# An AdaLN block with a state-space mixer on eight cores: the first loads put in another order, LayerNorm cut by tile, h held in halves, ScalarE's tables placed by hand, and all orders of work written anew

## The chip, the cores and the metric

The kernel runs on one Trainium2 chip with 8 cores. Each core works on half of one of four sequences, and no core waits for another. The time is the device time of the slowest core, in microseconds (us). A core has TensorE (PE in the rows; PEld is its weight load), VectorE (DVE), ScalarE (ACT), GpSimd (POOL) and SyncE (SP), which here only issues DMA transfers. TensorE runs at one of two clocks, 1.2 or 2.4 GHz; the profile gives the mean that was granted as a share of the higher one.

## What is computed

Shapes: x is 4 x 512 x 512, c is 4 x 512, everything f32.

```
mod = silu(c) @ wmod             -> sa, ca, ga, sb, cb, gb   (six rows of 512 per sequence)
ga, gb: sign kept, magnitude at least 0.25
h = layernorm(x) * (1 + ca) + sa
proj = h @ in_proj_w.T           -> gate (8192), xBC (8192 + 2048), dt (128)
xBC = silu(causal conv of 4 taps over time, per channel, + bias)
dt = softplus(dt + dt_bias);  dA = -exp(A_log) * dt;  cum = cumsum(dA)
y = state-space scan over 128 heads of 64, 8 groups share B and C (128 wide), + D * x
g = y * silu(gate), RMS-normalised within each of the 8 groups, * norm_w
x = x + ga * (g @ out_w.T)
h = layernorm(x) * (1 + cb) + sb
x = x + gb * (h @ W_base.T + b_base + LoRA of the 2 best of 8 experts, by a router on h)
```

## The kernel before

A core has 512 columns of time: two tiles of 128 that come ahead of its half (the prefix, of which only the state is needed; it is zeroed by a factor on cores that own the first half) and its own two tiles. Each f16 product is made of three matmuls, high by high, high by low and low by high, so that each weight and each activation is first split into an f16 "hi" (ScalarE, `split_hi`) and the f16 rest "lo" (VectorE, `split_lo`).

The work goes by the eight groups of heads, g = 0 to 7. For each group there are ten blocks of 128 channels, A.g.0 (B), A.g.1 (C) and A.g.2 to A.g.9 (x). For each, TensorE makes the product (`project`), ScalarE the first tap of the convolution out of PSUM (`tap0`), VectorE the other three (`tap`, line 1423), and ScalarE the silu. Then come transposes (`b_transposes` TB, `prefix_transposes` TP, `own_transposes` TO), the products with the step sizes (`prefix_x`, `x_dt`, `x_skip`, `x_weighted` on VectorE), the states (`prefix_state` PS, `tile_state` TS), the decays (`load_decay`, `mask` on GpSimd, `decay`: 16 exponentials on ScalarE for a tile, `weigh` on VectorE), `scores` SC, `intra` and `inter` IN, the gate (`gate` G, `gate_silu`), `g_transposes` TG and `out_product` with `accumulate`. T = 2g and 2g + 1 are the two own tiles of group g; a last index of 0 or 1 is the half of the heads.

Ahead of the groups stand the modulation (`weighted(r, k)` multiplies a 1 MB row r of wmod by silu(c), `first_columns` sums it over partitions, `first_shift_scale` reads the sums), LayerNorm (`stats`, `ln_scale` on GpSimd, `normalize`, `turn_x`), h (`prefix_h`, `own_h`, `h_head`, `h_rest`) and the chain of dt (`dt_product`, `dt_biased`, `dt_exp`, `dt_log`, `dt_inverse`, `dt_sums`, `decays_of_dt`, `dt_weights`, then `lay_columns`). Behind the groups stand the mixing of x (`mixed`), a second LayerNorm, the router and the base product (`ffn_...`).

Nothing is scheduled at run time. Each engine has its own list of calls, written out, and each call waits on semaphores. Weights come in 512 KB pieces into five buffers `raw` in the order of the table PIECES: piece i is loaded once piece i - 5 has been split. PSUM has eight banks: three for projections and gates, taken in turn by the table PROJ, two for transposes and scores (XFILL), one for the states (SFILL), one for `intra`, one for `out_product`. Before a fill, TensorE waits until the reader of the fill that held the same bank has ended: three entries back in PROJ, two in XFILL (`claim_proj`, `claim_x`). A bank with scores SC.T comes free only once both halves of `weigh(T, ...)` have read it.

ScalarE's function tables are loaded before a call whose function is in none of the loaded ones; the compiler puts such a load in (ACT_TABLE_LOAD in the rows). There are 40 in the program. The five of the dt chain stand at lines 1060 to 1075, with a return to silu between.

## Time and profile before

| | us |
|---|---|
| median of 3 runs | 612.14 |
| lowest, highest of the runs | 610.11, 691.26 |
| profiled execution, its own time | 614.82 |
| its span on the slowest core (core 2) | 613.0 |
| spans of the other cores | 599.5 to 606.6 |
| PE, DVE, ACT, POOL busy | 556.0, 554.8, 461.2, 282.8 |

The span runs from the first to the last instruction of a core; 1.8 us of the execution's own time lie around it. The highest of the three runs was a disturbed one. Busy shares of 91% for two engines at once say that neither can be much emptier; they don't say where the idle time is. The matmuls' ends are modelled and overlap, so the start times of their rows, not their lengths, give their rate.

### The profile page before, as it was taken

How to read it: one execution, taken by the hardware profiler on the slowest of the kernel's cores; microseconds unless marked ns; L12 is line 12 of the kernel's file. 1: busy time of each engine (PE TensorE's matmuls, PEld its weight loads, DVE VectorE, ACT ScalarE, POOL GpSimd, SP SyncE). 2: the span in 40 equal slices, each digit the busy share in tenths (PEclk: the TensorE clock that was granted, in tenths of full speed). 3: DMA queues.
4: the chain of work that ended last, by engine and by line, in shares of the span. 5: the costliest groups of instructions: out<-in, count | busy, mean ns of one | idle time of the engine just before them, and what ended most of it. 6: DMA issues, size and time to landing. Idle time of an engine off the chain costs nothing.

```text
span 613.0 us, 9728 instructions; the slowest of 8 cores (599.5 to 613.0 us)
## 1 busy us (share of the span) xinstructions
PE 556.0 (91%) x3217; PEld 293.2 (48%) x3217; DVE 554.8 (91%) x789; ACT 461.2 (75%) x838; POOL 282.8 (46%) x222
## 2 busy tenths in 40 slices
PE   0778989999999999999999999999999899978877
PEld 0533535555455545545555555555454455534443
DVE  4889988999999999999999999999998999996753
ACT  0597987689977997699778986897769969593420
POOL 1001348425555266515662666245652685435830
PEclk9788989999999999999999999999999999986978
DMA  8855442364453254334544525343724442632200
GB/s 237 218 169 142 143 137 70 108 236 113 164 163 110 83 175 144 120 137 138 171 138 140 138 104 173 137 138 126 217 77 167 142 145 92 206 127 80 70 1 34
DMA packets 24369, 83.18 MB, mean 136 GB/s; under 512 B 3072, under 2 KB 3584, under 8 KB 24320
## 3 DMA queue, kind: packets, MB, share of 16 engines
q1 hardware_dynamic: 24032, 82.56, 42.6%
q8 instruction: 26, 0.43, 0.3%
q14 instruction: 23, 0.19, 0.1%
q10 hardware_dynamic: 288, 0.00, 0.0%
HBM read 81.90 MB, written 0.66 MB: 135 GB/s over the span
## 4 chain that ended last, share of the span: by engine, by line
PE 47%; DVE 27%; issue 12%; ACT 10%; DMA 3%; SPq 0%; DVEq 0%; ACTq 0%; POOL 0%; POOLq 0%
PE bank L447 11%; PE bank L449 11%; PE bank L448 11%; DVE z L1423 6%; DVE wo_lo L1415 5%; DMA raw<-in_w 3%; DVE wx_lo L1415 3%; PE bank L568 3%; ACT wo_hi L942 2%; DVE dec L1466 2%; PE bank L533 2%; DVE xpre L1430 2%; PE bank L587 2%; PE bank L673 1%; PE bank L554 1%
## 5 line engine op out<-in xcount | busy, mean ns | idle before, releaser
L1423 DVE SCALAR_TENSOR_TENSOR z<-bank,conv_c,z 128x511 f32<-128x511 f32 (+3 forms) x240 | 168.2, 715 | 7.9 <-ACT z L951 6.2
L447 PE MATMUL bank<-hT_hi,wx_hi 128*128 128x512 f16 (+1 forms) x320 | 119.6, 374 | 5.2 <-DVE z L1423 4.9
L449 PE MATMUL bank<-hT_hi,wx_lo 128*128 128x512 f16 (+1 forms) x320 | 119.5, 373 | 0.0
L448 PE MATMUL bank<-hT_lo,wx_hi 128*128 128x512 f16 (+1 forms) x320 | 119.4, 373 | 0.0
L951 ACT ACTIVATE z<-bank,conv_c 128x512 f32<-128x512 f32 x80 | 60.2, 755 | 58.8 <-PE bank L449 58.8
L2278 POOL TENSOR_TENSOR s_lo<-dec,s_hi 128x1024 f16<-128x1024 f32 x32 | 74.8, 2337 | 49.7 <-ACT s_hi L1013 49.7
L2260 POOL TENSOR_TENSOR x_lo<-xdt,x_hi 128x512 f16<-128x512 f32 x32 | 41.5, 1298 | 96.4 <-ACT x_hi L989 96.3
L1006 ACT ACTIVATE dec<-dec,cols 128x128 f32<-128x128 f32 x256 | 76.9, 389 | 0.2
L2285 POOL TENSOR_TENSOR g_sb<-g_sb,yin 128x512 f32<-128x512 f32 x32 | 44.3, 1386 | 52.5 <-DVE yin L1473 35.7
L2266 POOL TENSOR_SCALAR_AFFINE_SELECT dec<-dec 128x1024 f32<-128x1024 f32 x32 | 36.0, 1132 | 62.3 <-DMA dec<-cum_dram 60.9
L1415 DVE SCALAR_TENSOR_TENSOR wo_lo<-raw,nw,wo_hi 128x512 f16<-128x512 f32 x64 | 56.8, 928 | 6.0 <-ACT wo_hi L942 6.0
L1415 DVE SCALAR_TENSOR_TENSOR wx_lo<-raw,wx_hi 128x1024 f16<-128x1024 f32 x40 | 55.3, 1387 | 0.9 <-ACT wx_hi L942 0.9
L447 PE MATMUL bank<-wo_hi,gT_hi 128*128 128x512 f16 x128 | 49.2, 384 | 3.6 <-DVE gT_lo L1488 3.6
L447 PEld LDWEIGHTS bank<-hT_hi,wx_hi 128*128 128x128 f16 x320 | 31.8, 99 | 42.6 <-issue 7.7
L448 PEld LDWEIGHTS bank<-hT_lo,wx_hi 128*128 128x128 f16 x320 | 31.8, 99 | 37.7 <-issue 10.3
L447 PE MATMUL bank<-wg_hi,hT_hi 128*128 128x512 f16 x128 | 48.8, 381 | 1.0 <-DVE z L1423 1.0
L448 PE MATMUL bank<-wo_lo,gT_hi 128*128 128x512 f16 x128 | 49.3, 385 | 0.0
L449 PE MATMUL bank<-wo_hi,gT_lo 128*128 128x512 f16 x128 | 49.2, 384 | 0.0
L1415 DVE SCALAR_TENSOR_TENSOR wg_lo<-raw,wg_hi 128x1024 f16<-128x1024 f32 x32 | 48.8, 1530 | 0.2
L448 PE MATMUL bank<-wg_lo,hT_hi 128*128 128x512 f16 x128 | 48.8, 381 | 0.0
L449 PE MATMUL bank<-wg_hi,hT_lo 128*128 128x512 f16 x128 | 48.7, 381 | 0.0
L449 PEld LDWEIGHTS bank<-hT_hi,wx_lo 128*128 128x128 f16 x320 | 31.6, 99 | 35.3 <-issue 1.5
(184 smaller groups left out, 1233.3 us busy)
## 6 DMA issues: line engine op xcount, KB each, us to landing
raw<-in_w SPq DMA_DIRECT2D x119, 512.0 KB, 4.8
dec<-cum_dram SPq DMA_DIRECT2D x32, 512.0 KB, 6.6
xpre<-in_x SPq DMA_DIRECT2D x4, 256.0 KB, 3.9
raw<-in_x SPq DMA_DIRECT2D x2, 256.0 KB, 4.2
out<-xc SPq DMA_DIRECT2D x2, 256.0 KB, 2.0
S<-in_wdt SPq DMA_DIRECT2D x1, 256.0 KB, 5.4
raw<-in_w SPq DMA_DIRECT2D x1, 256.0 KB, 2.6
raw<-in_bb SPq DMA_DIRECT2D x1, 256.0 KB, 3.9
```

Source lines behind the costliest of these rows:

```text
L447: mm(out_ap, ah, bh, start=(k == 0), stop=False)
L448: mm(out_ap, ah, bl, start=False, stop=False)
L449: last = mm(out_ap, al, bh, start=False, stop=(k == n_k - 1))
L568: mm(sbank[:, :], CT[:, g % 2, m * P:(m + 1) * P], (S0, S1)[m][:, h, :], start=True, stop=True).then_inc(in_done, 1)
L951: A(z[:, n % 3, 0:w], proj_bank(("A", g, j))[:, 0:w], ACT.Identity, bias=conv_w(g, j, 4), scale=conv_w(g, j, 3)).then_inc(t0_done, 1)
L1006: r = A(v, v, ACT.Exp, bias=cols[:, 3 * (T % MT), c:c + 1], scale=-1.0)
L1415: ins = V.scalar_tensor_tensor(lo, r, scale, hi, op0=ALU.mult, op1=ALU.subtract)
L1423: V.scalar_tensor_tensor(zv, proj_bank(("A", g, j))[:, 0:w - s], conv_w(g, j, 3 - s), zv, op0=ALU.mult, op1=ALU.add).then_inc((t1_done, t2 ...
L2260: G.tensor_tensor(x_lo[:, g % 2, q, :], xdt[:, n % NXD, :], x_hi[:, g % 2, q, :], ALU.subtract).then_inc(xlo_done, 1)
L2266: G.affine_select(out=v, in_=v, compare_op=ALU.is_ge, fill=FAR, base=0, pattern=[[0, HH], [1, P]], channel_multiplier=-1).then_inc(mask_do ...
L2278: G.tensor_tensor(s_lo[:, h, :], dec[:, u % ND, :], s_hi[:, h, :], ALU.subtract).then_inc(slo_done, 1)
L2285: G.tensor_tensor(v, v, by(yin[:, h, :], CQ), ALU.add).then_inc(add_done, 1)
```

## The change

1. **Loads.** SyncE issues the modulation between the tiles of x: x tile 0, a piece of row 1, x tile 1, three more pieces, x tiles 2 and 3. Behind them stand two pieces of x weights instead of one of gate weights and one of x weights.
2. **LayerNorm by tile.** Variance, `ln_scale`, `normalize` and `turn_x` go tile by tile, where `ln_scale` took all four at once.
3. **h in halves.** The f32 h of each of four k-slices has a buffer of its own (`h32`, which is the space of `xc`), where two buffers of `z` were used in turn; prefix and own half are made, split and waited for apart (`hhp_done`, `hlp_done` beside `hh_done`, `hl_done`).
4. **Tables.** `preload_act_table_set` is written by hand: silu at the start; for dt one set that holds exp and log, loaded in `dt_exp`, and silu again behind `decays_of_dt`; exp ahead of the first wait of each `decay` and silu behind it; exp ahead of `ffn_h`. There are 36 loads.
5. **Orders.** PROJ, XFILL, SFILL, PIECES and the five lists of calls are new.

```diff
 PROJ = fills(
-    "A.0.0 A.0.1 A.0.2 A.0.3 A.0.4 A.0.5 A.0.6 A.0.7 G.0.0 A.0.8 A.0.9 G.0.1 A.1.0",
+    "A.0.0 A.0.1 A.0.2 G.0.0 A.0.3 A.0.4 A.0.5 A.0.6 A.0.7 A.0.8 A.0.9 G.0.1 A.1.0 A.1.1 A.1.2 A.1.3 G.1.0 A.1.4 G.1.1 A.1.5 "
...
 XFILL = fills(
-    "TP.1.1 SC.2 TO.1.2 TP.1.2 TP.1.3 TO.1.3 SC.3 TG.2.0 TG.2.1 TB.2 TP.2.0 TO.2.0 TG.3.0 TG.3.1 TO.2.1",
+    "TB.1 TG.0.0 TG.0.1 TP.1.0 TO.1.0 TG.1.0 TG.1.1 SC.2 TP.1.1 TO.1.1 TO.1.2 TP.1.2 TP.1.3 SC.3 TO.1.3",
...
             load_x(0)
+            load("m", 1, 0)
             load_x(1)
+            load("m", 0, 0)
+            load("m", 0, 1)
+            load("m", 1, 1)
             load_x(2)
             load_x(3)
-            load("m", 0, 1)
-            load("m", 0, 0)
-            load("m", 1, 1)
-            load("m", 1, 0)
-            load("g", 0, 0, 0)
             load("x", 0, 0)
             load_dt_weights()
...
             def decay(T):
                 act.wait_ge(cols_done, 2)
+                nc.scalar.preload_act_table_set("exp_and_others")
...
+                nc.scalar.preload_act_table_set("silu_and_others")
...
             def dt_exp():
+                nc.scalar.preload_act_table_set("natural_log_exp_and_others")
...
-            def ln_scale():
-                pool.wait_ge(ve_done, 1)
-                G.tensor_tensor(lnr[:], ve[:], neghalf[:], ALU.pow).then_inc(lnr_done, 1)
+            def ln_scale(t):
+                pool.wait_ge(ve_done, t + 1)
+                G.tensor_tensor(lnr[:, t:t + 1], ve[:, t:t + 1], neghalf[:, 0:1], ALU.pow).then_inc(lnr_done, 1)
```

In the loop over the groups TensorE had, for group g, `prefix_transposes(g, 3)`, `own_transposes(g, 3)`, `gate(2g + 1, 0)`, `scores(2g + 1)`. It now has `prefix_transposes(g, 3)`, `gate(2g + 1, 0)`, `project(g + 1, 1)`, `scores(2g + 1)`, `own_transposes(g, 3)`. `scores(2g + 2)` moved ahead too: it stood behind `project(g + 1, 9)`, and stands ahead of `project(g + 1, 7)`. By XFILL the scores of the odd tile took the bank of TP.g.3 and now take that of TP.g.2; TB.g took the bank of TG.2g.0, and from g = 2 takes that of SC.2g - 1, the scores of the tile before; TO.g.1 takes the bank of SC.2g.

**First place.** VectorE at the start, before the change: statistics of the four tiles (BN rows), the first row of the modulation (L1526 to L1533), the four normalisations (L1519), the second row.

```order
L1512 BN_AGGR mv<-bn 128x2
L1515 TENSOR_SCALAR ve<-mv 128x4
L1526 TENSOR_SCALAR raw<-raw,silu_c 128x512
L1528 SCALAR_TENSOR_TENSOR raw<-raw,silu_c 128x512
L1531 SCALAR_TENSOR_TENSOR raw<-raw,silu_c 128x512
L1533 SCALAR_TENSOR_TENSOR raw<-raw,silu_c 128x512
L1519 TENSOR_SCALAR xpre<-xpre,mv,lnr 128x512 x4
L1526 TENSOR_SCALAR raw<-raw,silu_c 128x512
```

The same place in the changed kernel, where L1548 to L1555 are the modulation and L1541 is a normalisation:

```order
L1537 TENSOR_SCALAR ve<-mv 128x1
L1541 TENSOR_SCALAR xpre<-xpre,mv,lnr 128x512
L1548 TENSOR_SCALAR raw<-raw,silu_c 128x512
L1550 SCALAR_TENSOR_TENSOR raw<-raw,silu_c 128x512
L1553 SCALAR_TENSOR_TENSOR raw<-raw,silu_c 128x512
L1555 SCALAR_TENSOR_TENSOR raw<-raw,silu_c 128x512
L1541 TENSOR_SCALAR xpre<-xpre,mv,lnr 128x512
L1553 SCALAR_TENSOR_TENSOR raw<-raw,silu_c 128x512
L1555 SCALAR_TENSOR_TENSOR raw<-raw,silu_c 128x512
L1533 BN_STATS bn<-xpre 128x6
L1535 BN_AGGR mv<-bn 128x2
L1537 TENSOR_SCALAR ve<-mv 128x1
```

The modulation moved ahead of tiles 2 and 3, whose statistics now stand behind all of it.

**Second place.** ScalarE in the dt chain, before the change: `dt_log` is L1066, `dt_inverse` L1071, silu L973.

```order
L1066 ACT_TABLE_LOAD
L1066 ACTIVATE x_hi<-x_hi 128x512
L942 ACTIVATE wg_hi<-raw 128x1024
L951 ACTIVATE z<-bank,conv_c 128x512
L1071 ACT_TABLE_LOAD
L1071 ACTIVATE x_hi<-x_hi 128x512
L973 ACT_TABLE_LOAD
L973 ACTIVATE BT<-z 128x512
```

And now (`dt_log` L1080, `dt_inverse` L1085, `decays_of_dt` L1089 and L1090, silu L981):

```order
L1080 ACTIVATE x_hi<-x_hi 128x512
L950 ACTIVATE wg_hi<-raw 128x1024
L1085 ACTIVATE x_hi<-x_hi 128x512
L959 ACTIVATE z<-bank,conv_c 128x512
L950 ACTIVATE wx_hi<-raw 128x1024
L1089 ACTIVATE x_hi<-x_hi 128x384
L1090 ACTIVATE x_hi<-x_hi 128x256
L1091 ACT_TABLE_LOAD
L981 ACTIVATE BT<-z 128x512
```

The loads between the steps are gone, `decays_of_dt` moved ahead of every silu, and the first silu stands behind the whole chain.

**Third place.** TensorE behind the last `out_product`, before the change: L655 transposes a tile of the second h, L663 is the router and LoRA product, L673 the base product, L677 a transpose for LoRA, L682 the LoRA product.

```order
L655 MATMUL bank<-ident,xpre 128x128 x4
L663 MATMUL bank<-raw,xpre 128x136 x4
L655 MATMUL bank<-ident,xpre 128x128 x4
L673 MATMUL bank<-raw,xpre 128x512 x4
L663 MATMUL bank<-raw,xpre 128x136 x4
L677 MATMUL bank<-ident,xc 128x128
L673 MATMUL bank<-raw,xpre 128x512 x4
L682 MATMUL bank<-raw,xc 128x512
```

The same place now (L660, L668, L678, L682, L687 in the same roles):

```order
L660 MATMUL bank<-ident,xpre 128x128 x4
L668 MATMUL bank<-raw,xpre 128x136 x4
L678 MATMUL bank<-raw,xpre 128x512 x4
L660 MATMUL bank<-ident,xpre 128x128 x4
L682 MATMUL bank<-ident,xc 128x128
L668 MATMUL bank<-raw,xpre 128x136 x4
L678 MATMUL bank<-raw,xpre 128x512 x4
L682 MATMUL bank<-ident,xc 128x128
L687 MATMUL bank<-raw,xc 128x512 x2
```

The base product of the first tile moved ahead of the second tile's transposes, and on VectorE `ffn_norm(0)` moved ahead of `mixed(1)`, which waits for the last `out_product`.

## Rows read from the trace of the kernel before

**Rows 1.** Cores: us from first to last instruction, mean granted clock.

```profile
core 0: 599.5 us, clock 0.990
core 2: 613.0 us, clock 0.965
```

**Rows 2.** Windows of core 2: PE, PEld, DVE, ACT, POOL busy; PEclk; DMA share; GB/s.

```profile
0.00:25.05 25.05, 6.13 (x33) 6.07 (x33) 15.35 (x35) 6.22 (x10) 1.82 (x8) 0.97 0.84 228
25.05:126.95 101.90, 91.94 (x494) 45.71 (x495) 94.15 (x140) 83.94 (x138) 34.91 (x26) 0.92 0.48 143
126.95:455.02 328.07, 319.44 (x1944) 169.72 (x1943) 317.70 (x422) 274.96 (x504) 171.84 (x133) 1.00 0.44 142
455.02:590.43 135.41, 122.99 (x703) 63.53 (x701) 115.62 (x161) 90.69 (x175) 71.23 (x53) 0.94 0.36 117
590.43:613.02 22.59, 15.53 (x46) 8.21 (x46) 12.01 (x33) 5.35 (x13) 3.04 (x3) 0.80 0.06 24
```

**Rows 3.** Waits of PE, 126.95 to 455.02: us in total, times, longest.

```profile
PE bank L547 <- DVE xpre L1430: 5.1, 5, 1.3
PE bank L524 <- DVE gT_lo L1488: 2.3, 3, 1.4
```

**Rows 4.** Timeline of DVE and ACT at the start, and the page's DMA issues.

```profile
8.50 0.69 DVE L1510 BATCH_NORM_STATS2 bn<-xpre 128x6 f32<-128x512 f32 x1 [1.35 <-DMA xpre<-in_x]
12.17 0.49 DVE L1526 TENSOR_SCALAR raw<-raw,silu_c 128x512 f32<-128x512 f32 x1 [2.55 <-DMA raw<-in_w]
raw<-in_w SPq DMA_DIRECT2D x119, 512.0 KB, 4.8
```

**Rows 5.** Windows of core 2 again, columns as in Rows 2.

```profile
0.00:30.80 30.80, 11.88 (x46) 7.90 (x47) 20.69 (x43) 10.81 (x16) 1.82 (x8) 0.89 0.85 227
30.80:103.05 72.25, 62.29 (x323) 30.93 (x321) 65.01 (x99) 62.63 (x106) 22.43 (x16) 0.93 0.47 139
```

**Rows 6.** Timeline of TensorE: first dt product, first projection, first stop at a bank.

```profile
25.05 0.58 PE L447 MATMUL bank<-hT_hi,s_hi 128*128 128x512 f16 x1 [3.68 <-DVE hT_lo L1570]
30.28 0.52 PE L447 MATMUL bank<-hT_hi,wx_hi 128*128 128x512 f16 x1
41.47 0.61 PE L447 MATMUL bank<-hT_hi,wx_hi 128*128 128x512 f16 x1 [4.38 <-DVE z L1423]
```

**Rows 7.** Timeline of ScalarE: a table load of the dt chain and what follows.

```profile
38.10 1.28 ACT L1066 ACT_TABLE_LOAD   x1
39.39 0.63 ACT L1066 ACTIVATE x_hi<-x_hi 128x512 f32<-128x512 f32 x1
```

**Rows 8.** Timeline of VectorE: the scans of dt, the first weigh, a wait in group 0.

```profile
48.73 1.32 DVE L1613 TENSOR_TENSOR_SCAN x_hi<-dec,x_hi 128x256 f32<-128x256 f32 x3
69.62 1.22 DVE L1466 SCALAR_TENSOR_TENSOR dec<-dec,bank 128x1024 f32<-128x1024 f32 x1
90.77 0.69 DVE L1473 TENSOR_TENSOR yin<-bank,cols 128x512 f32<-128x512 f32 x1 [1.56 <-PE bank L568]
```

**Rows 9.** Groups of VectorE in 191.79 to 256.52: busy us, mean ns; idle before.

```profile
L1423 DVE SCALAR_TENSOR_TENSOR z<-bank,conv_c,z 128x511 f32<-128x511 f32 (+5 forms) x31 | 21.8, 716 | 1.1 <-ACT z L951 0.9
L1415 DVE SCALAR_TENSOR_TENSOR wx_lo<-raw,wx_hi 128x1024 f16<-128x1024 f32 x5 | 6.1, 1216 | 0.2 <-ACT wx_hi L942 0.2
```

**Rows 10.** Timeline of the end: VectorE and TensorE behind the last product.

```profile
590.44 0.75 DVE L1659 SCALAR_TENSOR_TENSOR xc<-bank,rstd,wx_hi 128x512 f32<-128x512 f32 x1 [5.29 <-PE bank L449]
591.11 0.54 DVE L1677 TENSOR_SCALAR xpre<-xpre,mv,lnr 128x512 f32<-128x512 f32 x1
593.00 1.78 PE L663 MATMUL bank<-raw,xpre 128*128 128x136 f32 x8 [0.64 <-ACT xpre L1083]
595.58 1.12 PE L655 MATMUL bank<-ident,xpre 128*128 128x128 f32 x4 [0.79 <-DVE xpre L1677]
596.48 5.64 PE L673 MATMUL bank<-raw,xpre 128*128 128x512 f32 x8
603.00 3.60 PE L673 MATMUL bank<-raw,xpre 128*128 128x512 f32 x8
```

More of the change, by code:

```diff
@@ L1847, in _ @@
-            prefix_x(1, 0)
-            y_inter(1, 1)
-            y_all(1, 1)
+            y_inter(1, 0)
+            gT_rest(0, 0)
+            y_all(1, 0)
+            gT_rest(0, 1)
+            y_inter(1, 1)
+            split_lo("x", 1, 3)
+            split_lo("g", 1, 0, 0)
+            prefix_x(1, 0)
+            tap(1, 4, 1)
+            y_all(1, 1)
+            tap(1, 4, 2)
+            x_skip(1, 0)
+            split_lo("x", 1, 4)
+            x_dt(1, 0)
+            tap(1, 4, 3)
+            accumulate(0)
@@ L2057, in _ @@
+            x_dt(5, 3)
             split_lo("x", 6, 2)
[L2058 to L2061 removed]
             tap(6, 1, 1)
[L2063 removed]
             weigh(11, 1)
             y_inter(10, 1)
+            x_weighted(5, 3)
+            tap(6, 2, 1)
+            tap(6, 1, 2)
             tap(6, 1, 3)
[L2067 removed]
+            y_all(10, 1)
             tap(6, 2, 2)
+            tile_state(5, 1)
+            tap(6, 2, 3)
@@ L2163, in _ @@
-            tap(7, 4, 2)
-            gT_rest(12, 1)
-            y_inter(13, 1)
-            split_lo("g", 7, 0, 0)
-            split_lo("x", 7, 3)
-            tap(7, 4, 3)
-            weighted(2, 0)
+            weighted(2, 1)
+            gT_rest(12, 0)
+            tap(7, 4, 2)
+            y_all(13, 0)
+            y_inter(13, 0)
+            gT_rest(12, 1)
+            tap(7, 5, 1)
+            tap(7, 4, 3)
+            split_lo("x", 7, 3)
+            y_inter(13, 1)
+            gate_floor(2)
```

1484 lines of the change are left out of this document (706 added, 778 removed), and 3 rows, old and new, of the table XFILL.

## The prediction, made before the changed kernel was run

> **What bounds the kernel now.** I read the cores first. Core 2 ends at 613.0 us and core 0 at 599.5, with a granted clock of 0.965 against 0.990 [rows 1]. So part of the slowest core's time is clock, and it goes where TensorE stood idle shortly before. Next the span cut in five stages [rows 2]. From 126.95 to 455.02 TensorE is busy for 319.4 of 328.1 us at full clock, and VectorE for 317.7: both are nearly full, and an order can win there only the idle part of the one that leads, 8.6 us on TensorE. The other four stages are where time is lost. Up to 25.05 TensorE does next to nothing. In 25.05 to 126.95 it is busy for 91.9 of 101.9 us at a clock of 0.92. In 455.02 to 590.43 it idles 12.4 us, at 0.94. In the last 22.6 us it idles 7.1, at 0.80. Third, the waits in the full stage: the scores (L547) wait for `prefix_x` once a group, 5.1 us in five waits, and `b_transposes` (L524) for `gT_rest`, 2.3 us in three [rows 3]. Both are waits for a bank, not for data.
>
> The sum is made against the profiled execution's own 614.8 us, 2.7 above the median of the runs, 612.1.
>
> **The start.** The same bytes come in another order. Tile 3 of x ends 1 MB and is seen at 8.50; the first row of the modulation ends the second MB and is seen at 12.17 [rows 4]: 3.7 us a MB. In the new order x tile 2 and 3 end at 2.75 and 3.0 MB, some 14.9 and 15.8 us, and the modulation at 2.5 MB, 14.0 us. VectorE then has the two rows weighted by about 15.6 (four operations a row, about 0.75 each), the two late statistics by 17.8, shift and scale and the last normalisation by 19.2; before, shift and scale stood at 21.9. This is 2.7 us earlier, but it is not the start of the products. The second x piece needs the buffer of row 1 of the modulation, free at about 17.5, and takes 4.8 us to land [rows 4], 22.3. ScalarE splits it ahead of the own halves of h, so the first k-slice is ready at about 24.9. On VectorE four own halves (0.5 each), eight rests (0.35 each, half of a 0.7 operation on 512 columns [rows 9]), two weight splits at 1.15 and the dt weights come to 7.8 us, and with some 2.8 us of waits on ScalarE the fourth slice is whole at 29.8. Before, TensorE began with dt at 25.05 and with blocks at 30.28 [rows 6]; now it begins with block 0 at 24.9, and at 30.5 has 12 matmuls behind it as before. So I cost the new load order at **nothing** on TensorE, with ends from -2.7 (all that shift and scale gain) to +1.
>
> **Group 0.** Here VectorE leads. Up to 103.05, where block 3 of group 1 is not yet begun and block 1 is done, it was busy for 20.7 + 65.0 = 85.7 us and idle for 10.1 + 7.2 = 17.3 [rows 5]. The changed list, followed up to the same place, holds one `o` split and one tap more, one `weigh` and one `y_all` less (1.3 + 0.7 - 1.2 - 0.7, so 0.1), and about 1.0 of small operations for the halves: 86.8 us of work. Its idle time I follow call by call, with 0.70 a tap and 1.2 a split [rows 9]. The chain of dt decides it. In the rows a table load takes 1.28 us and the next operation starts 0.01 behind it [rows 7]; four loads fewer are 5.1 us on ScalarE, and the dt steps now stand in one run on VectorE. From 29.8, four x and g splits (4.7), an o split (1.3), five taps (3.2) and the dt steps to the end of the scans (4.9, at 0.65 a full step) make 14.1, so with short waits the scans end at 44.5; before it was 50.05 [rows 8]. The transposes of dt follow at about 50.6 for 56.5, the first `weigh` at 63.9 for 69.6 [rows 8]. With that the states, decays and `inter` of group 0 are no longer late for VectorE: waits like that of 1.56 us for `inter` [rows 8] go, and with them most of the 7.2. What stays is 9.8 us ahead of 29.8 and about 2.2 behind it: 86.8 + 12.0 = 98.8 against 103.05. The stop of TensorE at a bank for a tap, 4.4 us [rows 6], does not go: `project(0, 3)` now waits for a tap that stands behind the dt run, until about 47, with `gate(0, 0)` put in its place. It costs nothing as long as VectorE leads. **-4 us** (from -8, the whole idle time of that stretch, to +1).
>
> The Trainium skill (ScalarE: Activation LUTs, What ACT_TABLE_LOAD costs) puts each switch of set at 2.66 us, of which 1.38 is a drain; by that the four loads would be 10.6 us of ScalarE and not 5.1. The trace here disagrees, the neighbours of a load touch it [rows 7], and the measurement decides. As ScalarE is off the lead by then, the sum would change by an estimate of 1 us at most.
>
> **The full stage.** `scores` of the odd tile took the bank of TP.g.3 with 2.6 us of gate between; now it takes TP.g.2, and the next to need TP.g.3, `own_transposes(g, 3)`, has a gate and a block (5.2 us) in front. The wait was 1.3 at the longest [rows 3], so 2.6 us more of cover hide it. The wait of L524 goes with its bank. In their place `own_transposes(g, 1)` now waits for `weigh(2g, 1)`, which needs both halves of the decays; between `scores` and it lie two blocks and an `out_product`, some 10 us, where the decays of one tile take 6.1 on ScalarE. Of 8.6 us idle I take **-4**; VectorE, 10.4 us idle in that stage [rows 2], lets no more than that through safely. Ends: -8, and +6 if each of five groups gets one wait like the longest of the old ones, 1.3.
>
> **The last groups.** The same work, with three rows of modulation in it. On VectorE `prefix_x(7, 2)`, `tile_state(7, 0)`, `y_all(14, 0)` and an `o` split, 3.2 us, moved behind the last tap, and on TensorE 3 us more of work lies behind the last block, where it covers the chain into `out_product`. **-3** (from -8, two thirds of the 12.4 us idle, to +3).
>
> **The end.** `mixed(1)` waited for the last product until 590.44, and `ffn_norm(0)` behind it began at 591.11 [rows 10]; now the norm is done about 4 us before, and the router product of tile 0 needs no more than transposes and ScalarE. It ended at about 593.9 (the first four of the eight matmuls [rows 10]), and the base product can start there and not at 596.48: -2.6. It took 5.6 us at low clock where the second took 3.6 [rows 10]; without the idle time ahead of it part of these 2 us goes too. The second transposes and their copies, about 1, now stand behind it; the wait for the last LoRA copy goes. **-3.5** (from -5.5 to -1.5).
>
> **Sum.** 0 - 4 - 4 - 3 - 3.5 = -14.5: an own time of 600.3, and from the median of the runs 612.1 - 14.5 = **598**.
>
> **The rivals.**
> 1. *The full stage gives nothing and the start little.* VectorE is 97% busy there, and any wait it gets it keeps: the two waits of TensorE vanish and it waits for taps instead. For it: the two engines' busy times differ by 1.7 us in 328. Against it: VectorE had 10 us idle. 0 for the full stage, -2 for the start, -1 for the last groups, -3.5: -6.5, 605.6, say **606**.
> 2. *The clock.* If the idle stretches ahead of the end shrink on all cores, the slowest core is no longer one at 0.965. The next slowest core ended at 606.6, 6.4 below core 2. The clock in this trace falls only in stages with idle time: it is 1.00, the level of 2.4 GHz, in the full one, and 0.92, 0.94 and 0.80 in the three that idle in between [rows 2], a mean of both levels. 598 - 6.4 = **592**; against it, any core may take the place of the slowest.
> 3. *Slower: the scores' bank.* `own_transposes(g, 1)` waits for both `weigh` of a tile, and the decays stand in ScalarE's list behind work that itself waits for TensorE. It decides from the point where the decays of a tile end over 10 us after its scores. If it costs each of six groups as much as the only long stop at a bank in the trace, 4.4 us [rows 6], that is 26, with the other terms' -10.5 and without the -4: **628**.
> 4. *The early projections starve.* The order runs fewer blocks ahead of the decays than before. A start that loses the 5 us that `project(0, 3)` comes late, and gains nothing in group 0, gives +5 - 4 - 3 - 3.5: **607**; it falls with rival 1.
>
> **How the numbers follow.** Forecast 0.50, rivals 1 and 4 together 0.31, rival 2 0.13, rival 3 0.06. A measurement of this kernel tells about 2%, 12 us, from no change, so faster means below 599.9. The forecast's own spread, some 4 us either way, puts about two thirds of its chance below that, 0.34; with rival 2 and a twentieth from rival 1 this is 0.52. Within 2%: 0.42. Slower: 0.06. For 8 times in 10 the range takes in rival 2's low side and rivals 1 and 4 whole: 587 to 608.
>
> **What would show it.** In the changed profile: the first block's first matmul near 24.9 and the modulation's shift near 18.5 (start); the scans' end near 44.5 and the first `weigh` near 64 (dt); VectorE idle for 2 to 3 us instead of 7.2 between 30 and 99; no wait of `scores` for `prefix_x`, and less than 5 us of TensorE idle over five groups; the base product following the router product of tile 0 with no gap, and a last stage of about 19 us for 22.6. I would be wrong if ScalarE led somewhere (it is busy for 84% of the full stage), if a piece of weights came late in the new PIECES, or if TensorE waited for `weigh` at `own_transposes(g, 1)`.

## The result, and the profile after

The changed kernel takes 595.59 us (median of four runs, 595.31 to 596.35) against 611.12 for the kernel before: ratio 0.9753, 95% interval 0.9727 to 0.9779. In the profiled executions the slowest core went from 613.0 to 593.9 us. In some executions, of any kernel here, the cores of a die are granted a lower clock and take some per cent longer; the ratios are formed without these. The forecast, 598, is 2.4 us off, but two of its five terms had the wrong size by 4 us or more and one by 7, and they cancelled. The cores first:

```profile
core 1: 586.4 us, clock 0.986
core 7: 593.9 us, clock 0.981
```

The slowest core was 8 us above the median core before (613.0 against 604.9) and is 3 above it now (593.9 against 591.1). Next the span in stages. The cut in [rows 2] can't be reused, since g_transposes moved; the ends of out_product(1), (11) and (15) have the same work of TensorE behind them in both kernels, but for the scores of one tile (0.6 us), which the changed kernel has done by the first two and the old one has not. Windows of core 2 before, between these ends:

```profile
25.05:135.42 110.37, 100.39 (x535) 49.68 (x536) 102.11 (x149) 92.18 (x156) 37.13 (x28) 0.93 0.48 145
135.42:463.66 328.24, 319.63 (x1949) 170.18 (x1947) 318.14 (x424) 274.25 (x506) 170.91 (x132) 1.00 0.44 141
463.66:590.40 126.74, 114.35 (x660) 59.10 (x657) 107.21 (x151) 83.16 (x158) 69.95 (x51) 0.93 0.36 115
```

and of core 7 after (columns as in Rows 2):

```profile
0.00:25.79 25.79, 7.49 (x33) 6.45 (x34) 15.63 (x39) 6.74 (x13) 3.58 (x11) 1.00 0.71 210
25.79:136.54 110.75, 98.95 (x537) 49.88 (x538) 101.79 (x153) 88.50 (x157) 40.25 (x28) 0.95 0.46 145
136.54:453.40 316.86, 316.50 (x1945) 170.16 (x1944) 306.89 (x422) 273.66 (x503) 167.64 (x132) 1.00 0.43 147
453.40:575.68 122.28, 111.08 (x663) 57.89 (x662) 112.06 (x153) 81.75 (x154) 66.74 (x52) 0.96 0.35 120
575.68:593.88 18.20, 12.29 (x46) 6.50 (x44) 10.86 (x32) 4.04 (x12) 3.01 (x3) 0.94 0.08 29
```

What to see: the full stage holds the gain, 328.24 to 316.86, and TensorE is idle there for 0.36 us in 317. VectorE does the same operations (422 for 424) in 306.9 us instead of 318.1. Group 0 gained nothing, 110.37 to 110.75. VectorE's steps in it answer to [rows 6] and [rows 8]; timeline of VectorE in the changed kernel (shift, scans, first weigh):

```profile
18.82 0.22 DVE L1561 TENSOR_SCALAR mod_pre<-bank,small 128x4 f32<-128x4 f32 x1
46.76 1.32 DVE L1639 TENSOR_TENSOR_SCAN x_hi<-dec,x_hi 128x256 f32<-128x256 f32 x3
67.46 1.22 DVE L1489 SCALAR_TENSOR_TENSOR dec<-dec,bank 128x1024 f32<-128x1024 f32 x1
```

and of TensorE (first block matmul, the stop ahead of gate(0, 0), the stop ahead of scores(0)):

```profile
25.79 0.59 PE L453 MATMUL bank<-hT_hi,wx_hi 128*128 128x512 f16 x1 [4.66 <-DVE hT_lo L1596]
44.05 0.61 PE L453 MATMUL bank<-wg_hi,hT_hi 128*128 128x512 f16 x1 [5.11 <-DVE z L1446]
65.12 0.46 PE L553 MATMUL bank<-CT,BT 128*128 128x128 f32 x2 [2.86 <-DVE xw L1481]
```

Each step came earlier than before (the shift by 3.1 us, the first block by 4.5, the scans by 2.0, the first weigh by 2.2), but 0.3 to 3.6 us later than I had said. At the end, answering to [rows 10], the router product of tile 0 and the base product behind it:

```profile
576.76 1.46 PE L668 MATMUL bank<-raw,xpre 128*128 128x136 f32 x8 [0.64 <-ACT xpre L1098]
578.05 3.60 PE L678 MATMUL bank<-raw,xpre 128*128 128x512 f32 x8
```

No gap between them, and 3.60 us for the 5.64 at low clock before.

### Where VectorE's 11 us went

Groups of VectorE in the full stage, before (core 2), splits of weights only:

```profile
L1415 DVE SCALAR_TENSOR_TENSOR wo_lo<-raw,nw,wo_hi 128x512 f16<-128x512 f32 x40 | 37.2, 970 | 2.1 <-ACT wo_hi L942 2.1
L1415 DVE SCALAR_TENSOR_TENSOR wg_lo<-raw,wg_hi 128x1024 f16<-128x1024 f32 x20 | 33.5, 1676 | 0.2
L1415 DVE SCALAR_TENSOR_TENSOR wx_lo<-raw,wx_hi 128x1024 f16<-128x1024 f32 x26 | 33.2, 1282 | 0.9 <-ACT wx_hi L942 0.9
```

and after (core 7):

```profile
L1438 DVE SCALAR_TENSOR_TENSOR wx_lo<-raw,wx_hi 128x1024 f16<-128x1024 f32 x26 | 36.9, 1418 | 3.5 <-ACT wx_hi L950 3.5
L1438 DVE SCALAR_TENSOR_TENSOR wg_lo<-raw,wg_hi 128x1024 f16<-128x1024 f32 x21 | 29.7, 1416 | 0.0
L1438 DVE SCALAR_TENSOR_TENSOR wo_lo<-raw,nw,wo_hi 128x512 f16<-128x512 f32 x40 | 27.6, 745 | 0.3
```

The three sums are 103.9 us before and 94.2 after, most of the 11. The same form takes 970 ns in one list and 745 in the other. A split has two inputs in SBUF (raw and the high part). One that runs beside no GpSimd operation takes 0.74 us on 512 columns and 1.21 on 1024; of those that overlap one of GpSimd's `s_lo`, `g_sb`, `x_lo` or `S` operations many take much longer, up to 3.1, and others keep their time. Taps, which read a bank, take 716 and 713 ns. The clearest place is at the end of group 7 of the changed kernel. VectorE, two operations of 0.74:

```profile
548.05 5.05 DVE L1438 SCALAR_TENSOR_TENSOR wo_lo<-raw,nw,wo_hi 128x512 f16<-128x512 f32 x2 [1.08 <-ACT wo_hi L950]
```

GpSimd at the same time, and what TensorE then waits for:

```profile
547.89 4.65 POOL L2229 TENSOR_TENSOR s_lo<-dec,s_hi 128x1024 f16<-128x1024 f32 x2
```

```profile
554.95 2.07 PE L574 MATMUL bank<-S,CT 128*128 128x512 f32 x2 [4.00 <-DVE yin L1496]
```

The Trainium skill (SBUF — State Buffer, Who interferes with whom) has this as a rule: VectorE and GpSimd share one pair of ports, a VectorE operation with two inputs in SBUF contends with a GpSimd operation that reads SBUF, and one of the two blocks until the other is done. The traces here agree in this: no split that ran beside no GpSimd operation took over 1.23 us in either trace, those beside GpSimd reached 3.1, and taps, with an input in PSUM, keep their time. I had read the 1216 ns of [rows 9] as the price of a split of 1024 columns; the g splits of the same trace have a mean of 1676.

### The profile page after: what moved, and what is told of

It is laid out like the page before. It is cut to its first block, busy times and chain, and to the rows that moved or that the text cites. A ratio compares the mean times of both kernels' runs of the same rounds, so it can differ in the third digit from the quotient of the medians.

```text
span 593.9 us, 9727 instructions; the slowest of 8 cores (586.4 to 593.9 us)
## 1 busy us (share of the span) xinstructions
PE 546.3 (92%) x3217; PEld 290.9 (49%) x3217; DVE 547.2 (92%) x796; ACT 454.7 (77%) x838; POOL 281.2 (47%) x225
## 4 chain that ended last, share of the span: by engine, by line
PE 75%; DVE 13%; issue 4%; DMA 4%; ACT 3%; SPq 0%; DVEq 0%; ACTq 0%
PE bank L453 19%; PE bank L454 18%; PE bank L455 18%; PE bank L539 4%; DVE z L1446 4%; PE bank L560 4%; PE bank L574 4%; DMA raw<-in_w 4%; PE bank L593 2%; PE bank L567 2%; DVE wo_lo L1438 1%; DVE wx_lo L1438 1%; PE bank L678 1%; PE bank L614 1%; ACT dec L1015 1%
## 5 line engine op out<-in xcount | busy, mean ns | idle before, releaser
L1446 DVE SCALAR_TENSOR_TENSOR z<-bank,conv_c,z 128x511 f32<-128x511 f32 (+3 forms) x240 | 166.1, 713 | 2.5 <-ACT z L959 0.8
L2229 POOL TENSOR_TENSOR s_lo<-dec,s_hi 128x1024 f16<-128x1024 f32 x32 | 69.5, 2173 | 41.7 <-ACT s_hi L1023 41.6
L2236 POOL TENSOR_TENSOR g_sb<-g_sb,yin 128x512 f32<-128x512 f32 x32 | 42.9, 1341 | 78.3 <-DVE g_sb L1502 68.6
L2211 POOL TENSOR_TENSOR x_lo<-xdt,x_hi 128x512 f16<-128x512 f32 x32 | 39.6, 1238 | 74.5 <-ACT x_hi L997 74.5
L950 ACT ACTIVATE wo_hi<-raw,nw 128x512 f16<-128x512 f32 x64 | 42.4, 711 | 27.6 <-issue 26.6
L2217 POOL TENSOR_SCALAR_AFFINE_SELECT dec<-dec 128x1024 f32<-128x1024 f32 x32 | 34.8, 1106 | 45.0 <-DMA dec<-cum_dram 45.0
L1438 DVE SCALAR_TENSOR_TENSOR wo_lo<-raw,nw,wo_hi 128x512 f16<-128x512 f32 x64 | 52.0, 863 | 1.4 <-ACT wo_hi L950 1.1
```

What stands on the lines that cost most here:

```text
L950: ins = A(hi, r, ACT.Copy, scale=scale)
L1438: ins = V.scalar_tensor_tensor(lo, r, scale, hi, op0=ALU.mult, op1=ALU.subtract)
L1446: V.scalar_tensor_tensor(zv, proj_bank(("A", g, j))[:, 0:w - s], conv_w(g, j, 3 - s), zv, op0=ALU.mult, op1=ALU.add).then_inc((t1_done, t2 ...
L2211: G.tensor_tensor(x_lo[:, g % 2, q, :], xdt[:, n % NXD, :], x_hi[:, g % 2, q, :], ALU.subtract).then_inc(xlo_done, 1)
L2217: G.affine_select(out=v, in_=v, compare_op=ALU.is_ge, fill=FAR, base=0, pattern=[[0, HH], [1, P]], channel_multiplier=-1).then_inc(mask_do ...
L2229: G.tensor_tensor(s_lo[:, h, :], dec[:, u % ND, :], s_hi[:, h, :], ALU.subtract).then_inc(slo_done, 1)
```

## The experiments

Twelve kernels on three chips. On the chip of the first four rows below, cores 4 to 7 were granted a clock of 0.96 to 0.98 in the full stage, so there I read the cores 0 to 3 (0.98 to 1.00). The table has each stage on the median core (of 0 to 3 in these four rows): up to the first dense product, to the end of out_product(1), (11), (15), and to the end. The rows "before" and "changed" are the two executions shown above; neither kernel was profiled on the chip of the first four.

| kernel | start | group 0 | full stage | last groups | end |
|---|---|---|---|---|---|
| tap_early | 24.1 | 113.0 | 317.5 | 120.9 | 18.2 |
| split_late | 24.9 | 108.7 | 316.8 | 120.0 | 18.2 |
| vector_load | 24.4 | 108.2 | 322.7 | 125.4 | 18.2 |
| before_apart | 25.3 | 108.8 | 326.1 | 120.7 | 22.6 |
| before | 25.3 | 108.5 | 327.8 | 120.6 | 22.6 |
| changed | 25.0 | 108.8 | 316.8 | 122.1 | 18.2 |
| changed, again | 24.2 | 109.9 | 316.9 | 121.4 | 18.2 |
| auto_tables | 24.7 | 113.5 | 322.6 | 119.9 | 18.2 |
| x_first | 26.0 | 109.9 | 316.8 | 121.7 | 18.2 |
| scores_back | 24.3 | 109.8 | 316.8 | 121.0 | 18.2 |
| before_tables | 25.3 | 106.9 | 323.2 | 118.6 | 22.7 |
| before_tail | 25.9 | 107.4 | 328.8 | 120.6 | 18.9 |
| both_places | 24.3 | 109.2 | 316.8 | 115.5 | 18.2 |
| two_places | 25.1 | 109.7 | 316.8 | 115.6 | 18.2 |

Two executions of one kernel on two chips (changed, again) differ by 0.7 us at the start and in the last groups and by 1.1 in group 0, so less than that says nothing there; the full stage repeats within 0.1. The full stage holds five groups. Before they take 65.9, three times 64.7, and 67.9 us (median cores); in the changed kernel four times 63.1, and 64.6.

### The full stage: bank, table loads or VectorE

**scores_back**, the changed kernel with the odd scores where they were (their order, and `TO.1.3 SC.3` for `SC.3 TO.1.3` in XFILL):

```diff
 prefix_transposes(g + 1, 3)
+own_transposes(g + 1, 3)
 gate(2 * g + 3, 0)
-project(g + 2, 1)
 scores(2 * g + 3)
-own_transposes(g + 1, 3)
+project(g + 2, 1)
```

> The changed kernel with the scores of the odd tile where they stood before: own_transposes(g, 3), the gate and scores follow each other, project(g, 1) stands behind them, and the scores take the bank of the last prefix quarter (XFILL with TO.1.3 ahead of SC.3). Groups 1 to 5 only. My prediction gave the full stage 4 us for this and the like. Theory 1, the bank was the wait: the period of a group goes from 63.1 up to 64 or more, with waits of the scores for prefix_x of 1 us or so, and the median rises by 4 to 7. Theory 2, the bank makes waits only where VectorE is late as well, which it no longer is: the period stays within 0.3 of 63.1.

Measured: 596.01 us beside 596.33 for the changed kernel on the same chip, and the full stage the same to 0.1 us. Windows of three groups, out_product(3) to (9), on core 4:

```profile
198.73:387.93 189.20, 189.20 (x1163) 101.90 (x1162) 181.37 (x250) 163.18 (x300) 98.70 (x78) 1.00 0.47 142
```

Theory 1, mine, falls for the scores' bank: in the new order it makes no wait. Whether the new bank alone would end the wait in the old order no run shows. The second bank of the prediction, that of `b_transposes`, is not the old one in this kernel either (it is that of TO.g - 1.3), so this run says nothing of it.

**before_tables**, the kernel before with its loads by hand, **auto_tables**, the changed kernel without them:

```diff
 def decay(T):
     act.wait_ge(cols_done, 2)
+    nc.scalar.preload_act_table_set("exp_and_others")
...
         r.then_inc(ex_done, 1)
+    nc.scalar.preload_act_table_set("silu_and_others")
```

> The kernel before with its table loads by hand: exp ahead of each decay and silu right behind it, log and exp from one set in the dt chain, the load for the last softmax ahead of the last h. No order is changed. With the automatic loads put back into the changed kernel (run auto_tables) a group took 64.2 us instead of 63.1, out_product(0) came 4.5 us later, the whole 9. Theory 1, the loads by hand carry that gain in any order: the groups fall from 64.7 to 63.6 or less, group 0 shortens by 2 to 4, the median falls by 6 to 9. Theory 2, they help only together with the new orders, since here the waits of TensorE are for VectorE's prefix_x behind slow splits: the period stays at 64.4 or more and the median falls by less than 3.

> The changed kernel without its table loads by hand: each is put in where a function of another set comes, so exp, log and exp of the dt chain each bring one, and the one ahead of the last softmax comes inside its chain. My prediction counted the four loads fewer, 1.28 us each, as part of the 4 us of group 0. Theory 1, the dt chain decides: its scans end 2.5 to 4 us later, the stop of TensorE ahead of gate(0, 0) or project(0, 3) grows by as much, the first out_product ends 2.5 to 4 us later, and the end is 1 us longer. Theory 2, TensorE and the landings of the weights decide group 0: out_product(0) ends less than 1 us later and the median stays within 1.

Measured: auto_tables 604.70 us, ratio to the kernel before 0.989 (0.986 to 0.992) where the changed kernel has 0.976. before_tables has no ratio: its four runs took 602.17, 604.79, 627.44 and 647.50 us. In its trace, of the run of 604.79, the median core ends at 596.3 us instead of 604.9. Both kernels have 38 loads. Windows of three groups, out_product(3) to (9), before:

```profile
201.31:395.80 194.49, 190.45 (x1162) 101.35 (x1161) 187.53 (x250) 163.79 (x302) 101.83 (x78) 1.00 0.43 140
```

before_tables (core 0), then auto_tables (core 6):

```profile
196.23:387.48 191.25, 190.07 (x1163) 101.41 (x1161) 186.30 (x250) 162.72 (x302) 99.75 (x78) 1.00 0.41 141
```

```profile
203.51:396.20 192.69, 190.12 (x1164) 101.32 (x1162) 178.95 (x250) 162.99 (x300) 101.92 (x78) 1.00 0.50 140
```

and the changed kernel:

```profile
199.61:388.82 189.21, 189.21 (x1163) 101.70 (x1162) 181.64 (x250) 163.24 (x300) 98.68 (x78) 1.00 0.42 143
```

Put in by hand, the loads give the old order 0.9 us a group on the median core (1.1 on the slowest), 4.6 in the full stage and 8.6 in all; left out of the new order they cost 1.2 a group, 5.7 in the full stage and 8.1 in all. before_tables comes close to its theory 1 (63.75 us a group for 63.6 or less). In auto_tables group 0 and the end are told below; that it would lose in every group, neither of its theories had. TensorE's waits, before_tables (core 0, 210 to 400 us), where the scores waited 1.0 a group and now wait 0.4, then auto_tables (core 6, 140 to 400), where `intra` waits for a bank that `y_all` has to read:

```profile
PE bank L547 <- DVE xpre L1441: 1.1, 3, 0.4
```

```profile
PE bank L453 <- DVE g_sb L1494: 3.0, 4, 0.8
```

The number of loads in the loop is the same, and so is ScalarE's busy time. What differs is where one lies. ScalarE in auto_tables (core 2), behind the decays:

```profile
224.66 0.60 ACT L1004 ACTIVATE S<-bank 128x512 f32<-128x512 f32 x1 [1.33 <-PE bank L560]
225.15 1.05 ACT L950 ACTIVATE wx_hi<-raw 128x1024 f16<-128x1024 f32 x1
226.22 1.28 ACT L1027 ACT_TABLE_LOAD   x1
```

and in the changed kernel (core 2), the same place:

```profile
217.23 1.28 ACT L1017 ACT_TABLE_LOAD   x1
218.58 0.60 ACT L1004 ACTIVATE S<-bank 128x512 f32<-128x512 f32 x1
```

The automatic load waits for the function that needs it and stands in that function's way; ScalarE had been idle for 1.33 us just before. The load by hand, right behind the last exp, fills that idle time.

**before_apart**, the kernel before with splits moved away from GpSimd's operations, and **vector_load**, the changed kernel with VectorE's 2 us a group put back:

```diff
 y_inter(2 * g + 4, 0)
-split_lo("o", g + 2, 2)
 prefix_x(g + 2, 3)
 x_skip(g + 2, 3)
-split_lo("o", g + 2, 3)
-split_lo("x", g + 3, 2)
 x_dt(g + 2, 3)
 x_weighted(g + 2, 3)
+split_lo("o", g + 2, 2)
+split_lo("o", g + 2, 3)
+split_lo("x", g + 3, 2)
...
 split_lo("g", g + 3, 0, 0)
-split_lo("g", g + 3, 0, 1)
-split_lo("x", g + 3, 3)
 y_inter(2 * g + 5, 0)
 gT_rest(2 * g + 4, 0)
 y_all(2 * g + 5, 0)
 tap(g + 3, 4, 1)
+split_lo("g", g + 3, 0, 1)
+split_lo("x", g + 3, 3)
```

> The kernel before with its splits moved within VectorE's list in the loop over the groups: the two last o splits behind the x_weighted of the last quarter, the second g split behind the first tap of block 4. At their old places they took 2.33 to 2.42 us for two of 0.74 and 3.03 for one of 1.21 while GpSimd ran g_sb, x_lo and s_lo operations, about 3.7 us a group too much. Nothing else moves. Theory 1, VectorE's slow splits held the loop back: its groups take 63.2 to 63.8 us instead of 64.7 and the median falls from 611.1 by 4 to 6. Theory 2, the bank waits of the order on TensorE set the period: it stays at 64.7, the median within 1.5 us.

```diff
 for q, (hi, lo, r, scale) in enumerate(parts):
+    if p[0] == "o" and 1 <= p[1] <= 6 and p[2] < 3 and q == 0:
+        V.scalar_tensor_tensor(again[:], r, scale, hi, ...)
     ins = V.scalar_tensor_tensor(lo, r, scale, hi, ...)
```

> The changed kernel with three more VectorE operations a group in groups 1 to 6 (a half of an o split computed once more, into a buffer nobody reads; 0.74 us each, 2.2 us a group). It gives VectorE back what it was spared: its splits took 94.2 us in the full stage of the changed kernel and 103.9 in that of the kernel before, 2 us a group. Theory 1, VectorE's splits ran faster and that is where the gain of the full stage came from: a group's period goes from 63.1 back to 64.5 or more, six groups cost 8 to 12 us, the median is 604 to 607. Theory 2, the gain came from the banks and the order on TensorE, VectorE has 2 us of room a group: the period stays at 63.1 to 63.6, the median at 596 to 598.

The change of vector_load repeats one half of an `o` split, in three of the four pieces of a group; nothing reads the copy.

Measured: windows of three groups again, before_apart (core 1), then vector_load (core 0):

```profile
202.59:391.55 188.96, 188.96 (x1163) 101.85 (x1161) 179.70 (x250) 163.59 (x302) 105.49 (x78) 1.00 0.43 144
```

```profile
196.29:386.60 190.31, 189.92 (x1163) 101.40 (x1162) 186.40 (x259) 163.24 (x300) 101.04 (x78) 1.00 0.42 142
```

In the old order, with its scores and its automatic loads as they were, moving three kinds of split takes the whole idle time of TensorE away in the three groups that the edit reaches: 63.0 us a group, with VectorE busy for 179.7 us instead of 187.5 in the same 250 operations. Yet the time of before_apart did not fall, 615.94 against 616.83, ratio 0.999 (0.996 to 1.002): on cores 2 and 3 two of the three groups took 65.0 to 65.6 us without a wait, at a granted clock of 0.96 (below, on the hardware). So theory 1 holds for the wait, and not for the time on that chip. And the edit does two things. In the old order (core 2) `prefix_x` of the last quarter, for which the scores wait, stands right behind an `o` split:

```profile
218.16 2.42 DVE L1415 SCALAR_TENSOR_TENSOR wo_lo<-raw,nw,wo_hi 128x512 f16<-128x512 f32 x2
220.50 0.68 DVE L1430 TENSOR_TENSOR xpre<-bank,pw 128x512 f32<-128x512 f32 x1
```

The edit also puts `prefix_x` ahead of this split, and so lets the bank go up to 2.4 us sooner, where the wait was 1.0. So before_apart shows that the order of VectorE's list ends the wait; that the faster splits alone would, it does not show.

In the new order 2 us more a group cost 0.4 in the equal groups, which is theory 2; they cost 2.5 us in the first group of the stage at full clock, where TensorE stops for 1.96 at a bank for a tap, and 3 to 4 in the last groups. That VectorE is late there from group 0 is likely, and not shown. The median was 608.93, above the range of either theory, on that chip.

Together: before, TensorE waited 1.1 us in each of the three equal groups, 1.7 in the first and 2.9 in the fifth. The loads by hand take most of the wait of an equal group away, the splits moved behind `prefix_x` take it all; in the new order the loads are worth 1.2 us a group and VectorE's 2 us 0.4. The fifth group gained most, 3.3 us, and the least is shown of it. The loads by hand gave it 0.6 in the old order. A wait of 1.39 us ahead of its `b_transposes` is in before, before_tables and before_apart alike and in none of the kernels of the new order, where these have another bank; no run moved that bank alone. (By XFILL the old one was that of TG.2g - 2.0, and not of TG.2g.0 as said above.)

### Group 0

**tap_early**, one tap moved, and **both_places**, two:

```diff
 tap(0, 0, 2)
+tap(0, 0, 3)
 split_lo("g", 0, 1, 0)
 dt_u()
 tap(0, 1, 1)
 dt_rounding()
 tap(0, 1, 2)
-tap(0, 0, 3)
+tap(0, 1, 3)      # both_places only; it stood behind dt_to_end()
 dt_correction()
```

> The changed kernel with one VectorE operation moved: the last tap of block 0 of group 0 stands right behind its second tap, ahead of a g split and of the dt steps. In the trace of the changed kernel TensorE stood idle for 5.11 us ahead of the first gate product (44.05 us) until this tap had freed the bank. Theory 1, TensorE leads from there on: the stop shrinks to under 2 us, the two out_products of group 0 end 3 to 4 us earlier, the median falls from 595.6 by 3 to 4. Theory 2, the one my prediction went by, VectorE leads group 0: the stop shrinks, but TensorE waits the same time later, the dt scans come 0.7 us later, the median stays within 1 us.

Measured: 605.68 us (the kernel before 616.83 on that chip, the changed one not run there, so the median decides nothing), group 0 113.0 on its cores 0 to 3. TensorE in tap_early (core 2):

```profile
37.06 0.39 PE L453 MATMUL bank<-wg_hi,hT_hi 128*128 128x512 f16 x1 [1.28 <-DVE z L1446]
45.92 0.61 PE L453 MATMUL bank<-hT_hi,wx_hi 128*128 128x512 f16 x1 [6.10 <-DVE z L1446]
```

The stop of 5 us became 1.3 and 6.1, and the idle time of TensorE in group 0 is 12.7 to 13.4 us on these cores, for 11.2 on the median core of the changed kernel: nothing gained, rather lost. That is theory 2. In both_places (core 0) the next bank in line makes the stop, behind two of 1.26 and 1.68:

```profile
48.98 0.61 PE L453 MATMUL bank<-hT_hi,wx_hi 128*128 128x512 f16 x1 [4.27 <-DVE z L1446]
```

and group 0 is as long as it was. **two_places** also put project(0, 7) ahead of scores(0):

> The kernel of run both_places (two taps ahead of dt_correction, the last o split ahead of y_inter(14, 1)) with project(0, 7) ahead of scores(0), which waited 2.3 us for x_weighted. In both_places the two taps gained nothing, the idle time of TensorE in group 0 stayed at 10.2 to 13.8 us in four stops instead of one of 5, and the end gained 5 to 6 us. Theory 1, TensorE's idle time in group 0 is set by how far VectorE has come, whatever stands in front: out_product(0) ends within 1 us of both_places and the median is 590 to 591.5. Theory 2, each stop is a place that can be covered: 2 us less idle, 588 to 589.

```diff
-scores(0)
 project(0, 7)
+scores(0)
```

Measured: 590.83 us beside 596.33 for the changed kernel on that chip, all of it in the last groups; group 0 is at 109.7. Theory 1 holds in its numbers: TensorE is idle in group 0 for 11.8 us on the median core, 11.7 in both_places, so it is not the product in front that decides. That it is VectorE's way through the dt run fits all three runs, but no run shortened that way. **again** is the changed kernel once more, on that chip:

> The changed kernel once more, beside the three others of this job. All theories expect what it gave before: 63.1 us a group, 595 to 597 us.

Measured: 596.33 us.

**x_first**, x ahead of the modulation on the queue, VectorE and TensorE:

```diff
 load_x(0)
-load("m", 1, 0)
 load_x(1)
-load("m", 0, 0)
-load("m", 0, 1)
-load("m", 1, 1)
 load_x(2)
 load_x(3)
+load("m", 1, 0)
+load("m", 0, 0)
+load("m", 0, 1)
+load("m", 1, 1)
```

> The changed kernel with the old kind of start: the four tiles of x are loaded, weighed for their statistics and turned ahead of the four pieces of the modulation, on the queue, on VectorE and on TensorE. Nothing else is moved. My prediction: the new load order is worth nothing, as the first block waits for its weights and the halves of h. Theory 1 (that): the first block matmul moves by less than 1 us from the 24.9 of the median core, and so does the median. Theory 2, the modulation is on the path: shift and scale come 2 to 3 us later and the first block, the end of group 0 and the median with them.

Measured: 596.33 us, ratio 0.976 as the changed kernel; the first dense product at 26.0 on the median core for 25.0 and 24.2. Closer to theory 1: 1 to 1.7 us at that point, under 1 of the median of the runs, though the median core of its trace ends 2.1 us later.

### The end

**before_tail**, the kernel before with the new order of the end:

```diff
 ffn_logits(0)
-ffn_transposes(1)
 ffn_base(0)
+ffn_transposes(1)
+ffn_turn(0)
 ffn_logits(1)
-ffn_turn(0)
 ffn_base(1)
-ffn_lora(0)
 ffn_turn(1)
+ffn_lora(0)
 ffn_lora(1)
...
-mixed(1)
 ffn_norm(0)
+mixed(1)
```

> The kernel before with the new order of the end alone: the first base product ahead of the transposes of the second tile, the turns ahead of the LoRA products, and ffn_norm of tile 0 ahead of mixed(1) on VectorE. My prediction: 3.5 us of the gain are this, with ends 1.5 and 5.5. Theory 1: the stretch behind the last out_product takes 18.5 to 19.5 us on a core that is at full clock there and the median falls by 2 to 4.5. Theory 2, most of the end's gain comes from the clock and what stood before it: the stretch takes over 20 us on cores at half clock, and the median falls by less than 2.

Measured: ratio 0.993 (0.989 to 0.996), 4.4 us; the last stretch takes 18.9 us on all eight cores, here core 1:

```profile
583.20:602.10 18.90, 12.29 (x47) 6.51 (x44) 11.57 (x32) 5.32 (x13) 3.04 (x3) 0.94 0.07 28
```

Of the 22.6 before, two cores had 20.2, at a clock of 0.95 instead of 0.80. So the order is worth 1.3 at equal clock and 3.7 with the clock that its gap had cost. The changed kernel gains 0.7 more, 18.2. It is not the table load put ahead of the softmax: auto_tables, which lacks it, has 18.2 too, against what was expected there.

### The last groups, and a kernel that beats both

**split_late** put the slow split behind gT_rest(14, 1), both_places ahead of y_inter(14, 1), with its high part on ScalarE ahead of state_copy(7, 1). Both have y_inter(15, 0), gT_rest(14, 0) and gate_floor ahead of y_all(15, 0). VectorE's list in both_places:

```diff
 y_all(14, 0)
+x_skip(7, 3)
+x_weighted(7, 3)
 split_lo("o", 7, 1)
 split_lo("o", 7, 2)
-x_skip(7, 3)
-x_weighted(7, 3)
 weighted(5, 1)
+split_lo("o", 7, 3)
 y_inter(14, 1)
 y_all(14, 1)
 weigh(15, 0)
 weigh(15, 1)
 tile_state(7, 1)
-split_lo("o", 7, 3)
-y_all(15, 0)
+y_inter(15, 0)
 gT_rest(14, 0)
-y_inter(15, 0)
 gate_floor(5)
+y_all(15, 0)
```

> The changed kernel with one step of VectorE's list moved: the last o split (o, 7, 3) stands behind y_all(15, 1) and the last but one gT_rest instead of ahead of y_all(15, 0), with y_inter(15, 0) put ahead of y_all(15, 0). In the trace of the changed kernel this split took 5.05 us for two operations (0.74 us each where GpSimd is idle) while GpSimd ran its two s_lo operations (547.89 to 552.5), and TensorE stood idle for 4.00 us ahead of inter(15, 1) at 554.95. Theory 1, the two engines hold each other up when both work from SBUF, and this sits on the path: the split takes about 1.5 us at the new place, the idle time of 4.0 goes to under 1, the median falls by 3 to 4. Theory 2, the end of the chain hangs on GpSimd's own s_lo and g_sb operations: the idle time moves to the products of tile 15 and the median falls by less than 1.

> The changed kernel with two places of it moved. Start of group 0: the last taps of block 0 and of block 1 both stand ahead of dt_correction; with the first alone (run tap_early) the stop of 5 us ahead of gate(0, 0) shrank to 1.28 and another of 6.10 us came ahead of project(0, 3), which waited for the last tap of block 1. End of group 7: the last o split stands ahead of y_inter(14, 1) on VectorE and ahead of state_copy(7, 1) on ScalarE, x_skip and x_weighted stand ahead of the two o splits, y_inter(15, 0) and gate_floor ahead of y_all(15, 0); with the split behind gT_rest (run split_late) the wait for y_inter went, but out_product(14) waited 4.4 us for the split. Theory 1, both stops are one tap or one split that stands too late: TensorE's idle time up to the end of out_product(0) falls from 10 to 12 us to 5 to 7, that between out_products 13 and 15 from 10.1 to 6, together 7 to 9 us. Theory 2, the work just moves the wait on: less than 3 us together.

Measured: in split_late (604.93 us, where the kernel before has 616.83) the wait for y_inter is gone. The split took 2.98 us at its new place, where 1.5 was expected, and TensorE waits for it (core 3):

```profile
557.04 0.59 PE L453 MATMUL bank<-wo_hi,gT_hi 128*128 128x512 f16 x1 [4.39 <-DVE wo_lo L1438]
```

TensorE's idle time between out_products 13 and 15 went from 10.07 us to 9.55, which is theory 2's step: the wait moved on. In both_places the split takes 1.41 us for two. From out_product(13) to (15), the changed kernel (core 7), then both_places (core 4, its slowest):

```profile
518.98:575.68 56.70, 46.63 (x278) 24.33 (x277) 46.75 (x62) 30.24 (x57) 32.99 (x27) 0.91 0.33 112
```

```profile
520.19:570.13 49.94, 42.74 (x278) 22.61 (x277) 42.80 (x62) 30.24 (x57) 31.32 (x27) 1.00 0.35 124
```

Idle time 10.07 to 7.20, and the clock 0.91 to 1.00: 6.8 us, of which the idle time itself is 2.9 and the rest is clock. So theory 1 of both_places holds in half: the end gained, the start did not. The kernel takes 590.81 us, ratio 0.9667 to the kernel before (0.9631 to 0.9703), where the changed one has 0.9753. It beats both, and two_places does so on another chip.

## Why the prediction was right in sum, and wrong in three of its terms

14.5 us were forecast and 15.5 measured. That the sum is so near is luck: what the full stage gave beyond its term made up for group 0 and the last groups. Term by term, on the median core and on the slowest one of the profiled executions (sums -13.8 and -19.1):

| term | forecast | median core | slowest core |
|---|---|---|---|
| start | 0 | -0.3 | +0.7 |
| group 0 | -4 | +0.3 | +0.4 |
| full stage | -4 | -10.9 | -11.4 |
| last groups | -3 | +1.5 | -4.5 |
| the end | -3.5 | -4.4 | -4.4 |

**The start** held: the shift at 18.82 for about 18.5, the first block matmul at 25.0 on the median core (25.79 on core 7) for 24.9, and x_first puts the load order at 1 us or a little more.

**Group 0** failed. VectorE was to reach tap(1, 1, 3) at 98.8; it did at 101.4, with 86.1 us of work (I had 86.8) and 15.3 idle (I had 12.0): the scans ended 3.6 us late, at 48.1, and so did the first `weigh`. Worse, of VectorE's gain of 1.7 us nothing reached TensorE. The step that failed is "Here VectorE leads": I took VectorE's arrival at one tap for the length of the stage. TensorE idled for 11.8 us up to out_product(1) instead of 10.0: the stop at a bank stayed (ahead of gate(0, 0), not of project(0, 3) as I had put it), and one of 2.86 ahead of scores(0) is new. The smaller claim, that such a stop costs nothing by itself, held: covered in tap_early and both_places, it came back elsewhere. The loads by hand do give group 0 something, 1.7 us in the old order (before_tables) and 3.5 to 4.7 in the new (auto_tables); the new order of group 0 took that back. Which move of it did stays open: moving two taps and project(0, 7) gained nothing.

**The full stage** failed in its mechanism, and its size lies outside its own range (-8 to +6). I gave it 4 us for two banks, of the scores and of `b_transposes`. scores_back shows the first at nothing; the second has no run of its own. I also held the gain down because VectorE "lets no more than that through safely", and its work fell by 11 us. The 11.4 us on the slowest cores are 8.6 us of waits, now 0.4, and 3.1 of busy time of TensorE. These are waits as well: where TensorE stops, the modelled end of the matmul ahead covers some 0.2 us of the stop. From start to start, against the usual step of each kind of matmul, such covered parts come to 4.2 us before and 1.1 after. Of the 10.9 on the median core 5.7 hang on ScalarE's loads, moved into its idle time, as leaving them out shows. The other 5.2 came with the rest of the change, and how it divides is not shown: the load put back on VectorE, as much as its splits were spared, cost 0.4 us in an equal group. I had counted table loads only in the dt chain, and priced a split at one duration.

**The last groups** failed on the median core. The step "it covers the chain into `out_product`" failed: work moved under the last block, but the last `o` split, 1.41 us before on core 2 (2.75 on core 5), became one of 5.05 on the path, and TensorE's idle time in the stage fell by 1.0 us only, 12.2 to 11.2. The rest is clock: the median core had 0.986 in the stage before and 0.958 now. On six of eight cores it fell to 1.2 GHz inside the stop of 4.0 us that the split made, and stayed there for 10.2 us. Core 0 of the changed kernel, with 0.986 too, took 119.9 us for the 120.6 before, so at equal clock the order is worth some 0.7 there. The slowest core gained 4.5 because core 2 had been at low clock, 0.86 between out_products 13 and 15. That is part of **rival 2**: 5 us of the 19 between the slowest cores are this.

**The end** held, 3.5 for 4.4: before_tail has 3.7, of which 1.3 is order and the rest the clock of which I had put in a part. **Rival 3** did not show: no wait for `weigh` at own_transposes(g, 1) in the full stage. **Rival 1** was wrong: TensorE does not wait for taps instead. **Rival 4** was right that group 0 gains nothing, and wrong in its loss of 5 us ahead of it.

## What to carry to other kernels

Before an order is priced, list the operations of each kind with their durations, not with their mean: two lengths of one form on VectorE, beside GpSimd, mean that a place in the list can cost up to 2 us. Put a table load right behind the last function of the old set, where the engine waits anyway; the number of loads can stay. Where TensorE waits for a bank, ask first why its reader is late: here, with VectorE and ScalarE ahead, the old bank of the scores cost nothing. Before a stage's time is put down to an order, compare the granted clock: the last groups lost more to the clock than the order gave them.
